# Attention with P*V issued in two pieces by pairs of blocks, and the last maxima turned ahead of the rest of the pair

**Profile.** One profiled execution on the slowest core, in us unless ns is written; L12 is line 12 of the kernel. 1 busy time (PEld: TensorE's weight loads), 2 busy tenths in 40 slices (PEclk: granted clock), 3 DMA queues, 4 the chain that ended last, 5 costly groups with the idle time before them and its releaser, 6 DMA issues.

```text
span 58.7 us, 1441 instructions; the slowest of 8 cores (57.8 to 58.7 us)
## 1 busy us (share of the span) xinstructions
PE 53.3 (91%) x455; PEld 42.9 (73%) x455; DVE 33.2 (57%) x81; ACT 28.0 (48%) x59; POOL 34.2 (58%) x48
## 2 busy tenths in 40 slices
PE   2999979999999989989799979989999999999920
PEld 1777858666676946946675847869999999999900
DVE  0923430697875893890898574483099745236330
ACT  0943035772499588975688506397224202201000
POOL 3104000399999999999992144302969999950000
DMA  0493920099058700199700000000000000000022
GB/s 0 128 191 116 289 109 0 0 262 436 17 89 324 296 17 6 39 313 378 267 3 0 0 0 0 0 11 0 6 0 0 0 0 0 0 11 0 0 86 93
DMA packets 1815, 5.11 MB, mean 87 GB/s; under 512 B 208, under 2 KB 848, under 8 KB 1424
## 3 DMA queue, kind: packets, MB, share of 16 engines
q1 hardware_dynamic: 1664, 4.89, 27.0%
q10 hardware_dynamic: 144, 0.13, 0.7%
HBM read 4.76 MB, written 0.26 MB: 86 GB/s over the span
## 4 chain that ended last, share of the span: by engine, by line
PE 83%; DVE 6%; issue 3%; ACT 2%; DVEq 0%; ACTq 0%
PE bank L387 13%; PE bank L225 12%; PE bank L275 7%; PE bank L250 7%; PE bank L421 6%; PE bank L394 6%; PE bank L308 5%; PE bank L357 5%; PE bank L257 4%; PE bank L337 4%; PE bank L424 3%; DVE maxima L657 2%; PE bank L288 2%; PE bank L368 2%; PE bank L378 2%
## 5 line engine op out<-in xcount | busy, mean ns | idle before, releaser
L657 DVE TENSOR_REDUCE maxima<-bank 128x2 f32<-128x512 f32 x16 | 10.5, 688 | 3.5 <-PE bank L275 3.2
L558 ACT ACTIVATE probs<-bank 128x512 f32<-128x512 f32 x16 | 8.5, 595 | 2.3 <-PE bank L337 2.0
L813 POOL TENSOR_TENSOR ffn_lo<-ffn_raw,ffn_hi 128x2048 fp32r<-128x2048 f32 x2 | 9.1, 4568 | 0.0
L225 PE MATMUL bank<-const-bfloat16-1.0 128*128 128x256 bf16 x43 | 8.0, 360 | 1.1 <-PEq L870 1.1
L387 PE MATMUL bank<-h_hi,ffn_hi 128*128 128x256 f32 x32 | 8.2, 282 | 0.3 <-ACT h_hi L616 0.3
L387 PE MATMUL bank<-h_hi,ffn_lo 128*128 128x256 f32 x32 | 8.1, 280 | 0.0
L820 POOL TENSOR_TENSOR ffn_lo<-ffn_raw,ffn_hi 128x256 fp32r<-128x256 f32 x8 | 5.8, 737 | 3.6 <-DVE h_lo L762 3.6
L624 ACT ACTIVATE silu<-bank 128x256 f32<-128x256 f32 x8 | 3.1, 384 | 9.3 <-PE bank L394 9.3
L225 PEld LDWEIGHTS bank<-const-bfloat16-1.0 128*128 128x128 bf16 x43 | 5.4, 130 | 2.8 <-issue 1.1
L770 DVE TENSOR_TENSOR act_hi<-bank,silu 128x256 fp32r<-128x256 f32 x8 | 3.4, 419 | 6.8 <-ACT silu L624 6.8
L387 PEld LDWEIGHTS bank<-h_hi,ffn_hi 128*128 128x128 f32 x32 | 6.0, 188 | 0.5 <-issue 0.5
(11 more groups left out here) (90 smaller groups left out, 110.2 us busy)
## 6 DMA issues: line engine op xcount, KB each, us to landing
ffn_raw<-w_gate SPq DMA_DIRECT2D x1, 1024.0 KB, 6.1
ffn_raw<-w_hid SPq DMA_DIRECT2D x1, 1024.0 KB, 7.1
ffn_raw<-w_out SPq DMA_DIRECT2D x1, 1024.0 KB, 6.1
wqk_sb<-w_qk SPq DMA_DIRECT2D x2, 256.0 KB, 5.5
wv_sb<-w_v SPq DMA_DIRECT2D x1, 256.0 KB, 5.7
wo_sb<-w_o SPq DMA_DIRECT2D x1, 256.0 KB, 7.2
y<-y_sb SPq DMA_DIRECT2D x2, 128.0 KB, 1.7
const_sb<-consts SPq DMA_DIRECT2D x1, 169.5 KB, 2.8
```

Source lines behind the costliest of these rows:

```text
L225: nc.tensor.matmul(bank[free_bank][:, 1, :], ones_k, ones_n, start=True, stop=True)
L558: e = nc.scalar.activation(probs[step % 2][:, j, :, :], bank[T_BANK[2 * pair + i]][:, :, :], ACT.Exp, scale=DH ** -0.5)
L657: nc.vector.reduce_max(maxima[e][:, :, j, SHIFT_ROW[e]:SHIFT_ROW[e] + 1], bank[S_BANK[n]][:, :, :], AX.X) \
L813: nc.gpsimd.tensor_tensor(ffn_lo[w][:, :], ffn_raw[w][:, :], ffn_hi[w][:, :].bitcast(F32), ALU.subtract) \
```

**Old kernel.**

| | before |
|---|---|
| time, median of 3 runs | 60.42 us (60.34 to 60.56) |
| profiled execution, its own time | 60.31 us |
| its span, slowest core | 58.7 us (cores 57.8 to 58.7) |
| granted TensorE clock | 1.000 on all cores |
| TensorE matmuls busy | 53.3 us (91%) |
| weight loads, VectorE, ScalarE, GpSimd busy | 42.9, 33.2, 28.0, 34.2 us |
| share of the chain that ended last | TensorE 83%, VectorE 6%, issue 3%, ScalarE 2% |

**Task.**

```python
def _tc_rmsnorm(x, t, gw, gb, bw, bb):
    g = (t @ gw.T + gb)[:, None, :]
    b = (t @ bw.T + bb)[:, None, :]
    return g * x * rsqrt(mean(x * x, axis=-1, keepdims=True) + 1e-6) + b

def _attention(x, Wq, Wk, Wv, Wo):            # B=8, L=256, D=256, H=16, dh=16
    q, k, v = ((x @ W.T).reshape(B, L, H, dh) for W in (Wq, Wk, Wv))
    p = softmax(einsum('blhd,bmhd->bhlm', q, k) / sqrt(dh), axis=-1)
    return einsum('bhlm,bmhd->blhd', p, v).reshape(B, L, D) @ Wo.T

def _swiglu(x, gate_w, hid_w, out_w):         # hidden width 1024
    return silu(x @ gate_w.T) * (x @ hid_w.T) @ out_w.T

h = x + _attention(_tc_rmsnorm(x, t, g1...), Wq, Wk, Wv, Wo)
y = x + h + _swiglu(_tc_rmsnorm(h, t, g2...), gate_w, hid_w, out_w)
```

**Patch.** P*V of a step is issued in two pieces, blocks 0 and 2 and then blocks 1 and 3, each behind the exponentials of its own pair. In steps 1 and 2 the first piece goes ahead of the next step's fourth score and the second stays behind it. After the last step P*V of steps 2 and 3 run as two pieces each, and both matmuls of the skip connection follow them. In the last step the maxima are turned ahead of the rest of the previous pair's scores, as in the steps before. The second half of the rounding of the output weights moves from GpSimd to ScalarE.

```diff
--- before.py
+++ after.py
@@ -346,28 +346,30 @@
                 scores_t(step, pair, 1)
                 shift_scores_t(step, pair, 1)
 
-            def probs_v(step):
+            def probs_v(step, pair):
 
                 a, e = divmod(step, 2)
-                pe.wait_ge(exp_done, 2 * (step + 1))
-                if step == 0:
+                pe.wait_ge(exp_done, 2 * step + 1 + pair)
+                if step == 0 and pair == 0:
                     pe.wait_ge(v_placed, 2)
                 for m in range(TT):
-                    for j in range(BLOCKS):
+                    for j in PAIRS[pair]:
                         last = nc.tensor.matmul(bank[O_BANKS[step]][rows(j), e, :], v_aug[:, m, e, BLOCKS * a + j, :],
                                                 probs[step % 2][:, j, m, :], start=(m == 0), stop=(m == TT - 1))
-                last.then_inc(pv_done, 1)
-
-            def last_probs_v():
+                if pair == 1:
+                    last.then_inc(pv_done, 1)
+
+            def last_probs_v(pair):
 
                 a, e = divmod(STEPS - 1, 2)
-                pe.wait_ge(exp_done, 2 * STEPS)
+                pe.wait_ge(exp_done, 2 * STEPS - 1 + pair)
                 for t in range(TT):
                     for m in range(TT):
-                        for j in range(BLOCKS):
+                        for j in PAIRS[pair]:
                             last = nc.tensor.matmul(bank[LAST_O_BANK[t]][rows(j), e, half(t)], v_aug[:, m, e, BLOCKS * a + j, :],
                                                     probs[(STEPS - 1) % 2][:, j, m, half(t)], start=(m == 0), stop=(m == TT - 1))
-                    last.then_inc(pv_done, 1)
+                    if pair == 1:
+                        last.then_inc(pv_done, 1)
 
             def skip(t):
 
@@ -474,29 +476,31 @@
             for step in range(STEPS):
                 nxt = BLOCKS * (step + 1)
                 more = step + 1 < STEPS
-                if step == STEPS - 1:
-                    finish_scores_t(step - 1, 1)
                 turn_maxima(step)
-                if 0 < step < STEPS - 1:
+                if step > 0:
                     finish_scores_t(step - 1, 1)
                 scores_and_scores_t(nxt + 1 if more else None, nxt + 2 if more else None, step, 0)
                 if step == 0:
                     project_v(1, 0)
                 finish_scores_t(step, 0)
+                if 0 < step < STEPS - 1:
+                    probs_v(step - 1, 0)
                 if more:
                     scores(nxt + 3)
                 if step == 0:
                     project_v(1, 1)
                 if 0 < step < STEPS - 1:
-                    probs_v(step - 1)
+                    probs_v(step - 1, 1)
                 scores_and_scores_t(None, nxt + BLOCKS if step + 2 < STEPS else None, step, 1)
             finish_scores_t(STEPS - 1, 1)
-            probs_v(STEPS - 2)
-            pe.wait_ge(eps_placed, 1)
-            skip(0)
-            last_probs_v()
-            pe.wait_ge(eps_placed, 2)
-            skip(1)
+            for pair in range(2):
+                probs_v(STEPS - 2, pair)
+            last_probs_v(0)
+            last_probs_v(1)
+            for t in range(TT):
+
+                pe.wait_ge(eps_placed, t + 1)
+                skip(t)
             pe.wait_ge(wo_loaded, 16)
             for t in range(TT):
                 out_proj(0, t)
@@ -605,6 +609,7 @@
             exps(3, 1)
             parts(1)
             odd_part()
+            split_hi(OUT, 1)
             for t in range(TT):
                 act.wait_ge(wo_done, t + 1)
                 square(1, t, x1_bank(t))
@@ -848,10 +853,8 @@
                     place_minus_row(a, e)
             split_lo(GATE)
             split_lo(HID)
-            for part in range(2):
-                cols = slice(1024 * part, 1024 * part + 1024)
-                pool.wait_ge(ffn_loaded[OUT], 16)
-                nc.gpsimd.tensor_copy(ffn_hi[OUT][:, cols], ffn_raw[OUT][:, cols]).then_inc(ffn_hi_done[OUT], 1)
+            pool.wait_ge(ffn_loaded[OUT], 16)
+            nc.gpsimd.tensor_copy(ffn_hi[OUT][:, 0:1024], ffn_raw[OUT][:, 0:1024]).then_inc(ffn_hi_done[OUT], 1)
             finish_first_half()
             for t in range(TT):
                 invert_rms(1, t, t + 1)
```

**After the run.** New time over old: 1.028, so slower.

The changed kernel takes 62.11 us (median of 4 runs, 61.87 to 62.51) against 60.38 us for the one before (4 runs, 60.31 to 60.56): a ratio of 1.028, 95% interval [1.0254, 1.0307]. It is slower by 1.7 us.

The account below looks back on a forecast made before the run. The prediction took TensorE's chain of matmuls through the attention steps, with short waits for VectorE, to bound the kernel. It summed +1.70 - 0.37 + 0.35 = +1.7 us to 62.1 us, range 61.4 to 62.7, with 0.82 for slower.

Parts of the forecast that it names:

- The cost of a piece: P*V on TensorE: a pair fills half the columns, so its 8 instructions take as long as all 16, 1.00 us.
- the quarter: P*V on TensorE: a burst of four instructions, side by side, takes a quarter of 1.00 us, 0.25 us.
- The steps: Steps 1 and 2: the fourth score comes 0.85 us later in each, together +1.70 us.
- The price of the other outcome: If a pair takes half of 1.00 us, each step and the end save about 0.5 us: 59.2 us; faster 0.12.
- Turning the last maxima early: Last step: the early turn removes TensorE's wait for q_shift, saving 0.37 us.
- The end: Last two P*V in pieces, partly overlapping, bound by exponentials, skip matmuls off the path: an estimate of +0.35 us.
- the last two terms: The early turn of the last maxima, -0.37 us, and the end with P*V in pieces, +0.35 us.
- Moving half of the rounding from GpSimd to ScalarE: Output weights' rounding: GpSimd and ScalarE have room for it; no time was added to the sum.

**Why the prediction was right, and which of its terms were not.**

The main cause of the slower time is that each piece of P*V by a pair of blocks takes as long on TensorE as the whole P*V of four blocks. A block of P*V uses 32 of the array's 128 columns, and matmuls on different column blocks run at the same time. With four blocks, four matmuls were in flight and then eight; with two blocks, two and then four. The 16 rows of a whole P*V took 1.00 us, the 8 rows of a piece 0.99 us. With the pieces in the two steps alone the kernel took 62.13 us, against 60.44 us before in the same comparison; with these two steps put back and all other parts of the change kept it took 60.49 us, no different from before.

- **The cost of a piece** was forecast as a full 1.00 us, read from the bursts of four. It measured 0.99 us. The Trainium skill's page "TensorEngine Tiling (Array Packing)", under Tiling Modes, counts 128 by 32 as four tiles and says that different tiles can load weights and multiply in parallel; the trace agrees, with four rows starting together in whole P*V and two in a piece. Only the quarter was a little off: a burst adds 0.22 us and not 0.25, and the rest of the 1.00 us is starting and emptying.
- **The steps** were forecast to lose 0.85 us each, 1.70 us in all. The path from the projection to the scores behind P*V of the second such step grew by 1.55 us, 0.8 us a step: the pieces cost 0.99 us more and fill a wait of 0.15 us, and the fourth score takes 0.43 us instead of 0.47.
- **It is the columns and not only the number of pieces.** With the pieces cut by keys, so that each keeps all four blocks, 8 rows in the same places took 0.57 to 0.64 us, and the kernel 61.26 us. Matmuls of one block start about 0.22 us apart in all these kernels, whether two or four blocks run. In the last P*V of the kernel before, with 128 queries to a matmul instead of 256, they start 0.11 us apart, also where a block goes on from one output bank to the next, so the spacing does not come from adding up in one bank. Two cuts still are not free: two bursts took 0.57 us where half of four would be 0.50, and behind each piece the weight load of the next shape stood idle for 0.41 us, as it did behind the one whole P*V before. The same page of the Trainium skill, under Key Properties, says that changing the tiling mode drains TensorE; the idle 0.41 us agrees with that.
- **The price of the other outcome** does not follow from its own premise. If a piece took half of the 1.00 us, each step was said to save about 0.5 us and the time to be 59.2 us. But the wait to be filled was only 0.15 us, from 20.67 to 20.82, and two halves still add up to the whole, so a step could save no more than that.
- **Turning the last maxima early** was forecast to save 0.37 us, the wait for q_shift. This step failed. The wait went, but the turn now stands ahead of the scores that the next exponentials need. These began at 29.98 us, 21.63 us after the projection, where they began at 27.70, 19.50 us after it; 1.55 of these 2.13 us come from the pieces, and the other 0.58 us from the turn. The banks of the last scores come free only behind those exponentials, so TensorE waited 0.51 us there. Of two kernels with the same pieces in the steps and the old end, the one with the early turn (and the moved rounding) started P*V of step 2 later by 0.3 us and ended P*V of step 3 later by 0.2 us. Their times, 62.12 us with the turn and 62.13 us without, do not separate that.
- **The end** was forecast to lose 0.35 us, with a partly empty array. This step failed too: it gave back 0.2 us. There the two pieces of a step follow each other directly, and 16 rows took 1.01 us, as a whole P*V does. P*V of the last step took 1.44 us instead of 1.11, its second piece behind the last exponentials, but a skip matmul's 0.63 us no longer stands ahead of it. Both skip matmuls now run behind P*V, and from the end of P*V to the first matmuls behind the output projection it took 2.88 us, against 2.86 before. With the end alone put back the kernel took 62.12 us; that is not separable from the change's time by the runs, while the trace shows 2.68 us against 2.46 us for this stretch.
- The total of 62.1 us was met (62.11 us) partly because the last two terms, each wrong by about 0.6 us, missed in opposite directions. That part of the agreement is luck. The traces put 1.56 of the 1.7 us into the stretch up to the end of P*V; the rest is not followed to a place here.
- Moving half of the rounding from GpSimd to ScalarE cost nothing that shows: that row ran on ScalarE at 35.42 us between the last sums and the squares, and is not on the chain that ended last.

What stays open: the early turn was not run without the moved rounding, and its 0.2 us is seen in the traces and not in the times.

**What to carry to other kernels.**

Before a group of narrow matmuls is cut to fill a wait, look at how many start together. Here a cut by blocks left half of the column blocks empty, and a piece took as long as the whole (0.99 us against 1.00); a cut along the contraction kept them filled, and a piece took 0.57 to 0.64 us. The start and drain of each piece count as well (an estimate of 0.14 us here). And an instruction that is moved ahead to end one wait delays what it passes: follow the passed work to its next reader before counting the wait as saved. Here a wait of 0.37 us went, and one of 0.51 us came.

**What the hardware showed that was not expected.**

Two pieces that each fill half of the columns ran side by side when nothing stood between them, although the second comes later in the program. At the end of the changed kernel 16 rows of two pieces took 1.01 us; in the steps one such piece of 8 rows alone took 0.99 us. The stretches there (stretch, length, busy with the matmuls in flight, clock, DMA) have four and then eight in flight:

```profile
32.20:32.25 0.05, 0.05 (x4) 1.00 0.00 0
...
32.40:32.45 0.05, 0.05 (x8) 1.00 0.00 0
```

So the second piece did not wait for the first, and the order of these 16 rows in the program mattered little. In the steps a score of another shape stands between the two pieces, and there they did not overlap; no run took the score away from between them and changed nothing else.
